# Spreading softmax weights over channels with 64 contraction rows per matmul

## The diff under test

`spread_pi` gives each matmul only the 64 partitions that hold its strip, of the weights and of the moving rows: 0 to 63 for the strips 0 and 1, 64 to 127 for 2 and 3. The strips are issued in the order 0, 2, 1, 3. Strips 0 and 1 write the first 512 columns of `spread`, one PSUM bank, and 2 and 3 the second bank, as before. The number of matmuls, their columns and the semaphore stay.

```diff
@@ spread_pi(b, c)
                 reach(pe, u_ready, CH * b + c)
                 if c == 0:
                     reach(pe, pi_rows_ready, b + 1)
-                for j in range(STRIPS):
-                    ins = nc.tensor.matmul(spread[:, j * QT * P:(j + 1) * QT * P], widen[:, j, c], pi_rows[:],
+                for j in (0, 2, 1, 3):
+                    rows = slice(j // 2 * (P // 2), (j // 2 + 1) * (P // 2))
+                    ins = nc.tensor.matmul(spread[:, j * QT * P:(j + 1) * QT * P], widen[rows, j, c], pi_rows[rows],
                                            start=True, stop=True)
                 ins.then_inc(spread_done, 1)
```

## The computation

```python
w = (layernorm(x) @ W_qkv.T)                     # split in 16 heads of 16 channels
logits = sum((w / norm_over_tokens(w)) ** 2, axis=channels_of_head) * temp
Pi = softmax(logits, axis=heads)                 # one weight for each token and head
Pi_n = Pi / (sum(Pi, axis=tokens) + 1e-8)
dots = einsum('bhn,bhnd->bhd', Pi_n, w * w)
attn = 1 / (1 + dots)
x = x + (-(w * Pi) * attn) @ W_out.T + b_out
x = x + layernorm(x) @ weight.T + pooled(layernorm(x)) @ disha
```

## The kernel as it stood

| | |
|---|---|
| Time, median of 3 runs | 408.54 us (408.4 to 410.3) |
| The profiled execution's own time / its span | 410.37 us / 408.6 us |
| TensorE granted clock, mean | 0.994 |
| Busy, share of the span | PE 96%, PEld 88%, DVE 83%, POOL 75%, ACT 71% |
| Chain that ended last, by engine | PE 86%, DVE 8%, ACT 3%, issue 2% |
| Chain, by line | acc L1092 43%, acc L1081 18%, stage L1043 13%, logit L1132 4%, spread L1158 3% |
| VectorE waits for spread L1158 | 11.1 us in 15 waits |

### One profiled run, no edit

One profiled execution on the slowest core, in us unless ns is written; L12 is line 12 of the kernel. 1 busy time (PEld: TensorE's weight loads), 2 busy tenths in 40 slices (PEclk: granted clock), 3 DMA queues, 4 the chain that ended last, 5 costly groups with the idle time before them and its releaser, 6 DMA issues.

```text
span 408.6 us, 8314 instructions
## 1 busy us (share of the span) xinstructions
PE 392.1 (96%) x3014; PEld 357.8 (88%) x3014; DVE 337.7 (83%) x835; ACT 288.7 (71%) x635; POOL 305.3 (75%) x310
## 2 busy tenths in 40 slices
PE   8897979999999999999999999999999999999886
PEld 8665968989898998989899998989899998988885
DVE  4988788898888888798889888888889877787975
ACT  2685569696877969597777969597786969485331
POOL 2475368979788888969788897969788896945552
PEclk9999899999999999999999999999999999999999
DMA  7420020320405050220505041130505020202022
GB/s 274 144 91 2 1 104 0 108 102 31 176 0 208 2 194 13 102 107 2 205 2 207 2 160 47 70 137 2 206 2 207 0 104 3 103 2 103 2 101 106
DMA packets 6536, 35.07 MB, mean 86 GB/s; under 512 B 928, under 2 KB 1888, under 8 KB 2656
## 3 DMA queue, kind: packets, MB, share of 16 engines
q1 hardware_dynamic: 6144, 34.21, 22.4%
q10 hardware_dynamic: 352, 0.33, 0.3%
HBM read 17.76 MB, written 16.78 MB: 85 GB/s over the span
## 4 chain that ended last, share of the span: by engine, by line
PE 86%; DVE 8%; ACT 3%; issue 2%; POOL 0%; DVEq 0%; POOLq 0%; ACTq 0%
PE acc L1092 43%; PE acc L1081 18%; PE stage L1043 13%; PE logit L1132 4%; PE spread L1158 3%; PE spread L1043 2%; PE logit L1043 2%; DVE xt_lo L633 1%; DVE ln_stats L701 1%; DVE u_ch L783 1%; DVE x L823 1%; ACT xn L516 1%; ACT xt_hi L450 1%; PE acc L1043 1%; DVE x1t_lo L633 1%
## 5 line engine op out<-in xcount | busy, mean ns | idle before, releaser
L342 POOL TENSOR_TENSOR x<-x,z_scaled 128x512 f32<-128x512 f32 x60 | 77.3, 1305 | 15.6 <-ACT z_scaled L486 15.6
L329 POOL TENSOR_TENSOR u_lo<-u_ch,u_hi 128x1024 fp32r<-128x1024 f32 x29 | 69.9, 2411 | 15.2 <-ACT u_hi L468 15.2
L334 POOL TENSOR_TENSOR x_tok<-x_tok,bias 128x2048 f32<-128x2048 f32 x16 | 73.8, 4619 | 9.4 <-ACT xn L516 6.9
L823 DVE TENSOR_TENSOR x<-x_tok,acc 128x512 f32<-128x512 f32 x64 | 42.4, 679 | 17.4 <-PE acc L1092 17.2
L450 ACT ACTIVATE x1t_hi<-stage 128x1024 fp32r<-128x1024 f32 x31 | 31.9, 1030 | 34.3 <-PE stage L1043 34.3
L1092 PE MATMUL acc<-wo_hi,u_hi 128*128 128x256 f32 x256 | 54.7, 295 | 0.3 <-ACT z_scaled L486 0.3
L1092 PE MATMUL acc<-wf_hi,x1t_hi 128*128 128x256 f32 x256 | 54.4, 294 | 0.2
L360 POOL TENSOR_TENSOR ln_rstd<-ln_var,neg_half 128x8 f32<-128x8 f32 (+1 forms) x32 | 51.5, 1610 | 2.5
L1092 PE MATMUL acc<-wo_hi,u_lo 128*128 128x256 f32 x256 | 52.0, 285 | 0.0
L1092 PE MATMUL acc<-wo_lo,u_hi 128*128 128x256 f32 x256 | 51.9, 285 | 0.0
L1092 PE MATMUL acc<-wf_hi,x1t_lo 128*128 128x256 f32 x256 | 51.6, 283 | 0.0
(11 more groups left out here) (116 smaller groups left out, 909.3 us busy)
## 6 DMA issues: line engine op xcount, KB each, us to landing
x_tok<-in_L_attn_x_dram SPq DMA_DIRECT2D x15, 1024.0 KB, 5.8
out_dram<-x SPq DMA_DIRECT2D x15, 1024.0 KB, 4.2
x_tok<-in_L_attn_x_dram SPq DMA_DIRECT2D x2, 512.0 KB, 6.0
out_dram<-x SPq DMA_DIRECT2D x4, 256.0 KB, 2.5
raw_q<-in_L_attn_W_qkv_dram ACTq DMA_DIRECT2D x1, 256.0 KB, 5.6
raw_f<-in_L_ffn_weight_dram SPq DMA_DIRECT2D x1, 256.0 KB, 5.1
raw_o<-in_L_attn_W_out_dram SPq DMA_DIRECT2D x1, 256.0 KB, 5.3
bias<-in_L_attn_b_out_dram SPq DMA_DIRECT2D x1, 128.0 KB
```

The lines of the kernel that those rows point to most:

```text
L329: nc.gpsimd.tensor_tensor(u_lo[:, c], u_ch[:, c], u_hi[:, c].bitcast(F32), ALU.subtract).then_inc(u_lo_ready, 1)
L334: nc.gpsimd.tensor_tensor(x_tok[:, slot], x_tok[:, slot], bias[:].unsqueeze(1).to_broadcast([P, TILES, D]), ALU.add).then_inc(biased, 1)
L342: nc.gpsimd.tensor_tensor(x1[:, q, pair], x1[:, q, pair], z_scaled[:, pair], ALU.add).then_inc(out_ready, 1)
```

## Forecast, written ahead of the run

The prediction took TensorE to bound the kernel; per block -0.235 (overlap) + 0.20 (shape changes) + about 0.07 (weight load) = +0.035 us, times 32 = +1.1 us, giving 409.7 us, range 401.5 to 413.5.

## Measured

The edit cost 0.93% of the run time.

The changed kernel takes 412.3 us (median; 412.1 to 414.2), the kernel before 408.5 us: the ratio is 1.0093, 95% interval 1.0068 to 1.0117, so it is 3.8 us slower. Executions of both kernels fall in two groups about 2 us apart, by their granted clock (0.998 to 1.0, or 0.994 to 0.996): 408.3 to 409.0 and 410.3 us before, 412.1 to 412.4 and 414.0 to 414.2 us after; the profiled execution of before is of its upper group and the one of after of its lower, which is why the two spans differ by 1.7 us only.

A forecast was written before the change was run, and what follows sets the result against it.

The forecast's parts named there:

- TensorE bounds the kernel, so its time around the blocks reaches the end nearly whole: At the 32 spread blocks: TensorE, busy 96% of the span, passes time saved or added nearly whole to the end.
- Two halves stream side by side and save two steps of 0.117 us: In each spread block, two of four matmul steps go if the array's halves overlap: 32 x 0.235 = 7.5 us.
- Each change of shape costs 0.10 us of waiting, 0.20 us a block: Array shape changes twice in each spread block; each change loses 0.10 us, 0.20 us a block.
- A weight load that is no longer hidden may cost up to 0.10 us; 0.07 us was put in the sum: Around each spread block, an exposed weight load may cost up to 0.10 us more; about 0.07 us was summed.
- no change beyond 0.5%: Whole kernel: time stays within 0.5% of before, chance 0.42; forecast as no real change, slightly on the slow side.
- slower by over 0.5%: Whole kernel: the changed kernel is slower by more than 0.5%, chance 0.30.
- The rival in which a change of rows alone does not make the array wait (401 us): At the spread blocks: changing only the row split costs no wait, so the full 7.5 us comes off; no separate chance.
- The rival without overlap (417 us): At the spread blocks: halves do not overlap while shape changes cost, adding 32 x 0.27 us; no separate chance.

## Looking back

### Why the prediction was right, and which term of its sum was too small

The main cause of the 3.8 us is that a block of 64-row matmuls between 128-row ones makes TensorE change its array shape twice, and this costs 0.38 us a block, while streaming the halves side by side saves only 0.21 us (with all four matmuls on one half the block took 0.65 us and not 0.44) to 0.235 us (two steps of 0.117). The difference, 0.166 us a block in the trace, is the loss. With a single matmul of each block cut to 64 rows, so that nothing could be paired, the kernel took 419.6 us, 11.0 us over the 408.6 us of before; its trace shows 0.38 us more a block, and 32 x 0.38 = 12.2 us bounds that. How the 0.38 us divide into waiting and loading is read from the records and was not varied by itself.

- *TensorE bounds the kernel, so its time around the blocks reaches the end nearly whole.* Right for the 24 blocks from the fifth on. From one spread block to another twelve sequences on, the changed kernel needs 3.98 us more, 0.166 us each; for 32 blocks that would be 5.3 us, and the time rose by 3.8 us. The first blocks do not lose. In the kernel before and the one with the halves in the order 0, 1, 2, 3, which ran at nearly the same granted clock (0.994 and 0.996), the fifth block starts 47.18 us and 46.92 us after the first: halves are 0.26 us sooner there, not later. TensorE still waits on other engines in that part. The first block's first weight load waits for the softmax weights (0.36 us before, 0.37 us after) and the second block for VectorE (0.95 and 0.75 us), so that load was exposed before the change too: the first block went from 0.58 us (30.79 to the next group at 31.37) to 0.43 us (29.93 to 30.36), and from the start of the second block to the second group behind it there are 1.05 us before (34.94 to 35.99) and 1.00 us after (33.86 to 34.86). Behind the last block TensorE waits for VectorE in both traces (1.43 us before, 1.45 us after), so what that block loses there is covered. How much of the 0.26 us is the small difference in clock was not tried.
- *Two halves stream side by side and save two steps of 0.117 us.* Right. Two matmuls start together in the trace, and with all four on the same half the block took 0.65 us and not 0.44 us, the kernel 420.3 us and not 412.3 us. With the block issued twice, four more matmuls cost 0.21 us in halves and 0.47 us in full.
- *Each change of shape costs 0.10 us of waiting, 0.20 us a block.* Right in kind and about in size: 0.09 us ahead of the block, and another 0.09 us behind it (with a single 64-row matmul the two changes cost 0.38 us, of which the loads take 0.20 us). The column strips and the 64-row transposes of the kernel before had shown it: at a change of shape the next matmul starts 0.06 to 0.08 us before the modelled end of the last, while at the block in full shape it starts 0.16 us before (202.59 against 202.43; the prediction read 0.17). That is 0.08 to 0.10 us a change. The Trainium skill, TensorEngine Tiling (Array Packing), Key Properties, says that changing the tiling mode, not just the tile, drains TensorE; these traces agree for 64 rows, with 0.09 us at each change.
- *A weight load that is no longer hidden may cost up to 0.10 us; 0.07 us was put in the sum.* This is the term that was mis-sized. Such a load stands at both changes. Behind the block the next pair takes 0.34 us and not 0.24 us, and at its head the first matmuls are recorded for 0.39 us and not 0.28 us, as their load starts with them and no longer 0.22 us ahead. That is 0.20 us a block, not 0.07 us. The trace before showed both: at the column strips and at the matmul behind them the load starts in the same hundredth as its matmul (206.28, 207.28), while the prediction looked only at the pair behind. With 0.20 us the sum is -0.235 + 0.18 + 0.20 = +0.15 us a block, near the measured 0.166 us; the prediction had +0.035 us, so 1.1 us where 3.8 us were measured. The miss would have been larger (5.3 us against 1.1 us) had the first and last blocks lost as the others do.
- *Range and chances.* The time, 412.3 us, lies in the range of 401.5 to 413.5 us, which is 12 us wide and would have held a gain of 7 us as well, so it says little for the sum. The likeliest outcome named, no change beyond 0.5%, was not what came; slower by over 0.5% did, with a chance of 0.30. The rival in which a change of rows alone does not make the array wait (401 us) is refuted by the lone 64-row matmul. It rested on a misreading: the pair of 64-row transposes in the start, at 9.88 us, has the shape 64*128 in the trace, as the new spread matmuls have, so it changes the rows alone, and its successor already started only 0.08 us before its modelled end. The rival without overlap (417 us) has the right mechanism for four matmuls on one half; it came to 420.3 us, as it also left out the load at the head.

### What to carry to other kernels

A row-split block pays by its length: here two changes of shape cost about 0.38 us, and each pair of 256-column matmuls saves one step of 0.117 us, so 0.38 / 0.117 = 3.2 pairs, an estimate of six to seven matmuls, are needed to break even; four lost 3.8 us over the kernel and eight won 3.2 us against the full form at the same granted clock (4.2 us by the medians). Before splitting rows, count the changes of shape that the order of work makes, and for each of them both the wait until the array is empty and the first weight load, which was not done ahead at any of them here; an existing strip block in the same profile shows both, if its weight loads are read beside its matmuls. Where TensorE comes to a block from a wait, the cost ahead of it is not lost: the first two blocks here did not get dearer. A lone matmul with half its rows was no cheaper for it: three full ones and one half one cost 11.0 us more than four full ones.

### What the runs showed of the hardware that was not expected

- The issue order of the halves made no difference. With 0, 1, 2, 3, where the first two lie on the same half, the block still took 0.44 us (203.53 to 203.97) and two matmuls still started together; yet four on one half took 0.65 us. The reading that fits both is that the matmul of the free half started ahead of an earlier issued one that waited for its own. This is inferred, as the records do not name the strip. The Trainium skill, TensorE: Matmul & The Clock Gate, The mechanism, has matmuls start and end in program order; this reading of the two runs goes against that, and the measured 0.44 and 0.65 us decide.
- In these traces the weight load ahead of a block is hidden when it has the array shape of the matmul that runs, and not when it has another: it starts 0.22 us ahead of its matmul before, and not at all ahead of it after.
